# Layer 1's depthwise convolution on pairs of image rows, with its q, k and v written by four 32-column matmuls side by side

## The edit

The convolution works on pairs of image rows. One channel now fills a 64x64 block: two rows of 32 pixels in, two rows out, and three accumulating blocks (the pair before, the pair itself, the pair after) in place of five vertical taps. A matmul has 128 columns in place of 256, and a chunk has 48 matmuls in place of 40. To bring the two rows of a pair onto 64 partitions, the q, k, v matmuls write 32 channels of a half of the image each: four matmuls with 32 weight columns side by side, on different moving columns. The layout of channels and pixels follows this everywhere: x is stored by halves of rows, the turned tiles are written in another order of columns, the products are masked by eight small operations instead of one, the attention output is stored by eight transfers instead of two, the pointwise matrices are built for each tile with two halves. The tap table is longer and holds the edges as zeros, so that GpSimd's clearing is gone; a chunk's bands come in eight transfers instead of four.

```diff
-        tap = [sb(f"tap_band{i}", [P, 2, 2 * 5 * BAND]) for i in range(TBUF)]        # BAND = 68
+        tap = [sb(f"tap_band{i}", [P, 2, 4 * TAPW]) for i in range(TBUF)]            # TAPW = 3 * 72
...
                 def load_taps(m):
...
-                    for g in range(4):
-                        src = bass.AP(io["tap_table"].tensor, (m // CHUNKS * 4 + g) * TABLE + c * 10 * BAND,
-                                      [[1, 32], [TABLE // 2, 2], [1, 10 * BAND]])
-                        sp.dma_start(tap[m % TBUF][32 * g:32 * (g + 1)], src).then_inc(tap_in[m % TBUF], 16)
+                    u, c = m // CHUNKS, m % CHUNKS
+                    for part in range(8):
+                        g, r, row = part // 4, part // 2 % 2, 1 - part % 2
+                        table = ((g * UN + u) * 2 + row) * 2 * 32 * TAPW
+                        src = bass.AP(io["tap_table"].tensor, table + 4 * c * TAPW + 32 * r,
+                                      [[2, 16], [32 * TAPW, 2], [1, 4 * TAPW]])
+                        sp.dma_start(tap[m % TBUF][16 * part:16 * (part + 1)], src).then_inc(tap_in[m % TBUF], 16)
...
                 def qkv(u, b):
...
-                    for half in range(2):
+                    for s in range(2):
                         for t in range(CT):
                             for i, (wt, xt) in enumerate(((wh, xh), (wh, xl), (wl, xh))):
-                                last = nc.tensor.matmul(slot(key)[:, half, :], wt[u % 2][:, t, :],
-                                                        xt[m % 2][:, t, half * HALF:(half + 1) * HALF],
-                                                        start=(t == 0 and i == 0), stop=(t == CT - 1 and i == 2))
+                                columns = xt[m % 2][:, t, :].rearrange("p (a x n) -> p x a n", a=2, x=2)
+                                for q in range(4):
+                                    g, r = q // 2, q % 2
+                                    last = nc.tensor.matmul(slot(key)[32 * q:32 * (q + 1), s, :],
+                                                            wt[u % 2][:, t, 64 * g + 32 * s:64 * g + 32 * s + 32],
+                                                            columns[:, 1 - r],
+                                                            start=(t == 0 and i == 0), stop=(t == CT - 1 and i == 2))
...
                 def conv(u, c):
...
-                    pe.wait_ge(tap_cut, m + 1)
-                    bands = tap[m % TBUF][:].rearrange("p h (t k) -> p h t k", k=BAND)
-                    for il in range(2):
-                        for dy in range(5):
+                    pe.wait_ge(tap_in[m % TBUF], 128 * (m // TBUF + 1))
+                    for i in range(4):
+                        for d in range(3):
                             for g in range(2):
-                                for h in range(2):
-                                    lhsT = bands[64 * g:64 * (g + 1), h, 5 * il + dy, 0:2 * SIDE]
+                                for s in range(2):
+                                    lhsT = tap[m % TBUF][64 * g:64 * (g + 1), s, i * TAPW + d * TAPB:i * TAPW + d * TAPB + 64]
                                     last = nc.tensor.matmul(
-                                        slot(key)[64 * h:64 * (h + 1), g, il * 256:(il + 1) * 256], lhsT,
-                                        img[64 * g:64 * (g + 1), 16 * h + 2 * c + il, :, dy:dy + SIDE],
-                                        start=(dy == 0), stop=(dy == 4))
+                                        slot(key)[64 * s:64 * (s + 1), g, i * P:(i + 1) * P], lhsT,
+                                        img[64 * g:64 * (g + 1), s, 4 * c + i, :, d:d + PAIRS],
+                                        start=(d == 0), stop=(d == 2))
...
                 def store_att(half, j, b):
...
-                    pool.dma_start(io["att_high"][b, :, half * HT + j, :], ah[n % 2][:]).then_inc(a_stored[n % 2], 16)
-                    pool.dma_start(io["att_low"][b, :, half * HT + j, :], al[n % 2][:]).then_inc(a_stored[n % 2], 16)
+                    for name, src in (("att_high", ah), ("att_low", al)):
+                        for q in range(4):
...
+                            pool.dma_start(dst, rows).then_inc(a_stored[n % 2], 16)
...
                 def mask_kv(half, j, b):
...
-                    nc.vector.tensor_tensor(kv[:, half, b, :], ps_kv[:, 0:VK], mask[:], ALU.mult).then_inc(kv_masked, 1)
+                    for d in range(2):
+                        for a in range(2):
+                            src = 2 * d + a
+                            rows = slice(32 * src, 32 * (src + 1))
+                            for x in range(2):
+                                q = 2 * a + x
+                                last = nc.vector.tensor_tensor(kv[32 * q:32 * (q + 1), b, d, BK * q:BK * (q + 1)],
+                                                               ps_kv[rows, BK * src:BK * (src + 1)], mask[rows, :], ALU.mult)
+                    last.then_inc(kv_masked, 1)
```

More of the change, by code:

```diff
@@ L27 @@
 TAPS = 25
-BAND = 68
-TABLE = 32 * 5 * BAND
+TAPB = 72
+TAPW = 3 * TAPB
+TABLE = 2 * 32 * TAPW
 W_SCALE = 256.0
@@ L89, in norm_and_qkv @@
         dw = sb("w_depthwise", [P, 12, TAPS])
-        table = sb("tap_table", [P, 12, 5, BAND])
+        table = sb("tap_table", [P, 12, 2, TAPW])
         consts_in = sem("b_consts_in")
@@ L356, in fill_table @@
                     pool.wait_ge(table_cleared, 1)
-                    for g in range(4):
[L358 to L362, removed]
+                    for row in range(2):
+                        for pair in range(3):
+                            for to in range(2):
+                                dy = 2 * (pair - 1) + row - to
+                                if abs(dy) > 2:
+                                    continue
+                                first = pair * TAPB + 58 + to
+                                for e in range(5):
+                                    last = nc.gpsimd.tensor_copy(table[:, :, row, first + 2 * e], dw[:, :, 5 * (dy + 2) + 4 - e])
                     last.then_inc(table_filled, 1)
                     pool.wait_ge(table_filled, 1)
-                    for u in range(12):
-                        pool.dma_start(io["tap_table"][u * 4 * TABLE:(u + 1) * 4 * TABLE].rearrange("(c k) -> c k", c=P),
-                                       table[:, u].rearrange("p y k -> p (y k)")).then_inc(table_out, 16)
+                    for g in range(2):
+                        for u in range(12):
+                            dst = io["tap_table"][(g * 12 + u) * 2 * TABLE:(g * 12 + u + 1) * 2 * TABLE]
+                            pool.dma_start(dst.rearrange("(r c k) -> c r k", r=2, c=64), table[64 * g:64 * (g + 1), u]).then_inc(table_out, 16)
                     pool.dma_start(io["tap_table"][48 * TABLE:48 * TABLE + 64].rearrange("(c k) -> c k", c=4),
                                    table[0:4, 0, 0, 0:16]).then_inc(table_out, 16)
-                nc.gpsimd.memset(table[:].rearrange("p u y k -> p (u y k)"), 0.0).then_inc(table_cleared, 1)
+                nc.gpsimd.memset(table[:].rearrange("p u r k -> p (u r k)"), 0.0).then_inc(table_cleared, 1)
                 split(0, 0)
@@ L565, in upper, with by_half, in_rows @@
             return t[:].bitcast(BF16)[:, 2 * i * P + 1:2 * (i + 1) * P:2]
+        def by_half(t):
+            return t[:].rearrange("p (x y a) -> p y x a", x=2, y=16)
+        def in_rows(t):
+            return t[:].rearrange("p (y x a) -> p y x a", x=2, y=16)
         with nc.Block() as block:
@@ L1005, in linear_attention @@
     TBUF = 3
+    KTS = 2
+    PAIRS = SIDE // 2
+    BK = VK // 4
     with ExitStack() as ctx:
@@ L1011, in linear_attention @@
         wl = [sb(f"w_qkv1_low{i}", [P, CT, P], FP16) for i in range(2)]
-        pwb = sb("w_pointwise_blocks", [P, UN, P])
-        mask = sb("head_mask", [P, VK])
+        pwb = sb("w_pointwise_blocks", [P, 2, 2, P])
+        pwc = sb("w_pointwise", [P, 2, UN, D1])
+        heads = sb("heads", [P, HPT])
+        mask = sb("block_mask", [P, BK])
         ident = sb("ident1", [P, P])
         xh, xl = [[t[:, i] for t in keep["x_pair"]] for i in range(2)]
-        raw = [sb(f"qkv1_{i}", [P, N]) for i in range(2)]
-        img = sb("rows_of_x", [P, SIDE, B, PAD])
-        tap = [sb(f"tap_band{i}", [P, 2, 2 * 5 * BAND]) for i in range(TBUF)]
[L1019 to L1022, removed]
+        raw = [sb(f"qkv1_{i}", [P, 2, HALF]) for i in range(2)]
+        img = sb("pairs_of_rows", [P, 2, 32, B, PAIRS + 2])
+        tap = [sb(f"tap_band{i}", [P, 2, 4 * TAPW]) for i in range(TBUF)]
+        cx = sb("conv_of_x", [P, 2, 32, B * PAIRS])
+        cv = [sb(f"conv{i}", [P, 2, HALF]) for i in range(2)]
+        kT = [sb(f"k_relu_t{i}", [P, NB, P]) for i in range(KTS)]
         kTl = [sb(f"k_relu_t_back{i}", [P, NB, P]) for i in range(2)]
         vT = [sb(f"v_t{i}", [P, NB, VK]) for i in range(2)]
-        kv = sb("kv", [P, 2, B, VK])
+        kv = sb("kv_blocks", [P, B, 2, VK])
```

(93 more changed lines are left out.)

45 lines of the change are left out of this document (21 added, 24 removed).

## What the kernel has to compute

```python
qkv = jnp.einsum('oc,bchw->bohw', w_qkv, x)                       # 1536 channels
y = conv_general_dilated(qkv, w_dw, padding=[(2, 2), (2, 2)], feature_group_count=1536)   # 5x5, depthwise
agg = jnp.einsum('gok,bgkhw->bgohw', w_pw, y in groups of 8)      # pointwise, 8 x 8
q, k, v = heads of 8 channels of concat([qkv, agg]), q and k through relu
vk = jnp.einsum('bhdn,bhen->bhde', [v, 1], k)
out = jnp.einsum('bhde,bhen->bhdn', vk, q)
out = out[:, :, :-1] / (out[:, :, -1:] + 1e-15)
x = batch_norm(jnp.einsum('oc,bchw->bohw', w_proj, out)) + x
```

## The kernel as it stood

| what | us |
|---|---|
| median of 3 runs | 3861.43 (3854.28 to 3864.59) |
| profiled execution: own time, span | 3863.29, 3861.5 |
| TensorE busy in the span | 3420.9 |
| VectorE, ScalarE, GpSimd busy in the span | 2084.5, 1600.8, 1298.8 |
| stretch 2000 to 3400 us: TensorE, VectorE, ScalarE busy | 1373.4, 601.6, 436.1 of 1400 |

### Profiler output for the unedited kernel

The page is one execution under the profiler, slowest core; times in us unless marked ns, Lnnn a source line. Parts: engine busy times, 40 slices in busy tenths (PEclk is TensorE's granted clock), DMA queues, the critical chain, the costliest instruction groups (busy, mean ns, idle before and its releaser), DMA issues. The chain is left out here.

```text
span 3861.5 us, 72992 instructions
## 1 busy us (share of the span) xinstructions
PE 3420.9 (89%) x29584; PEld 2056.8 (53%) x29584; DVE 2084.5 (54%) x2899; ACT 1600.8 (41%) x1584; POOL 1298.8 (34%) x1040
## 2 busy tenths in 40 slices
PE   6999967888888888889699999999999999969991
PEld 3444424444444444445367766776667667744440
DVE  5666657787877878887222543255324633441114
ACT  4232316766666766677122332233223322311114
POOL 3010117888887878889100011001001100000001
PEclk9999978999999999999899999999999999989995
DMA  5333231112222121221687677668766786432337
GB/s 198 130 146 125 98 137 56 46 60 90 70 87 94 45 106 56 96 76 45 217 304 245 254 253 257 244 237 272 272 219 227 274 283 218 156 109 92 104 120 315
DMA packets 200300, 621.08 MB, mean 161 GB/s; under 512 B 22517, under 2 KB 78453, under 8 KB 172329
## 3 DMA queue, kind: packets, MB, share of 16 engines
q1 hardware_dynamic: 172032, 517.51, 38.6%
q0 software_dynamic: 27584, 98.57, 6.7%
q10 hardware_dynamic: 360, 0.37, 0.0%
HBM read 446.14 MB, written 169.86 MB: 160 GB/s over the span
## 5 line engine op out<-in xcount | busy, mean ns | idle before, releaser
L587 POOL TENSOR_TENSOR exp_lo<-exp 128x1024 bf16<-128x1024 f32 x512 | 1015.0, 2010 | 217.4 <-ACT exp L843 216.8
L898 DVE TENSOR_REDUCE max_parts<-ps_s 128x1 f32<-128x512 f32 x1024 | 655.2, 682 | 203.0 <-PE ps_s L678 195.9
L843 ACT ACTIVATE exp<-ps_x,score_scale 128x1024 f32<-128x1024 f32 x512 | 558.7, 1108 | 133.1 <-PE ps_x L700 124.8
L1253 PE MATMUL ps_x<-x_pair,w_qkv_high 128*128 128x512 f16 x1536 | 460.8, 382 | 32.6 <-DMA x_pair<-x_low 29.6
L678 PE MATMUL ps_s<-k_int,q_int 128*128 128x512 bf16 x1024 | 357.7, 400 | 82.0 <-DVE max_parts L898 51.6
L1284 PE MATMUL ps_x<-rows_of_x,tap_band 64*64 64x256 f32 x7680 | 427.4, 380 | 0.9 <-issue 0.9
L1476 DVE STREAM_TRANSPOSE conv<-conv_of_x 128x1024 f32<-128x1024 f32 x96 | 185.0, 1928 | 399.4 <-ACT conv_of_x L1410 397.4
L700 PE MATMUL ps_x<-q_int,k_int 128*128 128x512 bf16 x1024 | 321.7, 397 | 79.4 <-ACT x_high_stage L818 38.9
L1464 DVE STREAM_TRANSPOSE rows_of_x<-qkv 128x1024 f32<-128x1024 f32 x96 | 190.3, 1982 | 357.4 <-ACT qkv L1368 243.7
L1284 PEld LDWEIGHTS ps_x<-rows_of_x,tap_band 64*64 64x64 f32 x7680 | 318.0, 133 | 107.0 <-issue 4.7
L716 PE MATMUL ps_o<-v_int,exp 128*128 128x65 bf16 x4096 | 329.0, 196 | 40.8 <-DVE o_t L929 35.9
(11 more groups left out here) (156 smaller groups left out, 5274.3 us busy)
## 6 DMA issues: line engine op xcount, KB each, us to landing
x_pair<-x_high SPq DMA_DIRECT2D x96, 1024.0 KB, 5.1
x_pair<-x_low SPq DMA_DIRECT2D x96, 1024.0 KB, 8.1
tap_band<-tap_table_scr SPq DMA_DIRECT2D x384, 170.0 KB, 3.5
qk_scr<-qkv_stage SPq DMA_DIRECT2D x64, 512.0 KB, 2.6
k_relu_t_scr<-k_relu_t POOLq DMA_DIRECT2D x64, 512.0 KB, 7.3
k_relu_t_back<-k_relu_t_scr SPq DMA_DIRECT2D x64, 512.0 KB, 7.7
v_scr<-qkv_stage SPq DMA_DIRECT2D x32, 512.0 KB, 2.6
q_pair<-qk_scr SPq DMA_DIRECT2D x32, 512.0 KB, 4.6
```

The costliest lines, as they stand in the source:

```text
L587: nc.gpsimd.tensor_tensor(ex_lo[j][:], ex[j][:], ex[j][:].bitcast(BF16)[:, 1::2], ALU.subtract).then_inc(lo_made, 1)
L843: nc.scalar.activation(ex[j][:], flat(xslot(b, key, first)[:]), ACT.Exp, scale=keep["score_scale"][:]).then_inc(x_evac, 1)
L898: nc.vector.tensor_reduce(part[h % 2][:, u // 2, u % 2:u % 2 + 1], ps_s[u % 2][:], AX.X, ALU.max).then_inc(s_max, 1)
L1253: last = nc.tensor.matmul(slot(key)[:, half, :], wt[u % 2][:, t, :], xt[m % 2][:, t, half * HALF:(half + 1) * HALF], start=(t == 0 and i = ...
```

## Measured

The edit cost 4.5% of the run time.

The changed kernel takes 4034.43 us (median of 4 runs, 4027.07 to 4038.0) against 3863.01 us: a ratio of 1.0446, 95% interval 1.0424 to 1.0468. It is 171 us slower. The profiled execution has a span of 4034.0 us against 3861.5.

What follows compares the result with a forecast made beforehand. TensorE was taken to set the pace; 3861 - 119 (convolution phases) + 12 (q, k, v groups) + 29 (switches) + 10 (rest) = 3793 us. Predicted 3795 us, between 3730 and 3885: faster 0.74, same 0.06, slower 0.20.

Steps and rivals of the forecast that it cites:

- The step that failed: Convolution tap loads: three buffers give one chunk per 3.1 us or more; 25.5 us a phase, 119 us less in twelve.
- 680 KB for a chunk before: Convolution tap loads: a chunk's taps were put at about 885 KB after the change instead of 680 KB.
- the four 32-column matmuls run at once: q, k, v tiles: a group of four keeps one full matmul's 216 ns; 5 ns more a group allowed, 12 us.
- The feared case: q, k, v tiles: 32-column matmuls run only two at a time, about 500 us more, some 4290 us; slower overall 0.20.
- the convolution on pairs of rows: Convolution: groups of four 128-column matmuls at 122 ns make 23.4 us a phase, if the 64x64 loads keep up.
- 12 + 29 us: q, k, v tiles: 12 us over 2304 groups, plus 29 us for switching blocks twice in 96 steps, 0.15 us each.
- The allowance of 10 us for the rest: Beside TensorE's work: eight small mask operations for one, scattered stores and the longer tap table, 10 us allowed.

## Review

### Why the prediction was wrong

**The main cause.** The convolution runs in 12 phases of eight chunks, and a chunk's 885 KB of tap bands no longer arrive in the time of its matmuls. They come in transfers that each write 16 neighbouring partitions; in the fifth phase these keep the DMA engines 94% busy and move 123 GB/s, where the kernel before, writing 32 partitions a transfer, moved 140 GB/s at 53%. With the tap loads left out the changed kernel took 3738 us, so they cost 296 of its 4034 us, and turn a gain of 122 us into a loss of 171. With the 885 KB in four transfers of 32 partitions instead of eight of 16 it took 3879 us at 210 GB/s, so about half of the cost goes with the narrow transfers. The other half is demand: 885 KB in the 2.65 us of a chunk's matmuls would be 334 GB/s. That it is the destination, and not the number of issues or packets, is shown by two kernels that differ in it alone: with two issuing queues in both, spreading each transfer over every eighth partition moved 220 instead of 137 GB/s, at nearly the same packets and bytes, and took 3888 instead of 4081 us.

The Trainium skill, page "SBUF — State Buffer", section "Door 1: The DMA port swizzle", states that a transfer's rate goes by how many of 16 ports its partitions reach, with an asymptote of about 109 GB/s for partitions 0 to 15 and 218 for 0 to 31. These runs agree for 32 partitions (210 GB/s, engines 95% busy); narrow transfers that follow each other gave 123 to 152, above the page's single transfer.

**The step that failed.** The prediction took the time of a tap load as a delay: issues, plus the 3.5 us to landing read from the kernel before, shared among three buffers, 3.1 us a chunk and 25.5 us a phase. A phase took 42.7 us on average (512.8/12). The landing had been measured with DMA engines half idle and other transfers; the sum had no term for their rate. What it asked for, 885 KB in 3.1 us, is 285 GB/s; the transfers gave 130 on average over ten phases. The queue's issues, taken at 0.35 us from the row of an image's load, have a median of 0.42 us for a tap load, but they were not the limit: with every second transfer issued from GpSimd's queue, the five phases in which GpSimd has no stores of the attention output to issue first took 44.5 us on average, against 45.8 with one queue. (That kernel took 4081 us: its loss lies in the seven other phases, where GpSimd's tap loads stood behind those stores.) A small slip in the sum: its 680 KB for a chunk before is counted in units of 1024 bytes, its 885 KB in thousands; in thousands the kernel before loads 696 KB.

**Right: the four 32-column matmuls run at once.** The q, k and v matmuls were forecast to keep their time although each is cut into four. In the changed kernel 23 groups of four start within 4.97 us, from

```profile
2570.28 0.61 PE L1262 MATMUL ps_x<-x_pair,w_qkv_high 128*32 128x512 f16 x8
...
2575.25 0.39 PE L1262 MATMUL ps_x<-x_pair,w_qkv_low 128*32 128x512 f16 x4
```

that is 216 ns a group, what one full matmul took before. The feared case, two at a time and about 4290 us, did not come.

**Right: the convolution on pairs of rows.** The forecast was 23.4 us of matmuls a phase, from the time of the pointwise matmuls; with the loads left out eleven of the twelve phases took 21.2 to 23.1 us, 21.2 where TensorE was busy throughout at a granted clock of 1.00. The first took 26.7.

**Right in kind, mis-sized: switching and the rest.** The prediction allowed 12 + 29 us for the q, k, v tiles and the switches between 32-column and whole blocks. With the tap loads left out the eleven stretches between the phases are 23.2 us longer than before, 2.1 us each. A switch took 0.10 us and not the 0.15 allowed (medians: 0.32 instead of 0.22 us from the last q, k, v group to the matmuls behind it, 1.88 instead of 1.78 from the start of 16 pointwise matmuls to the first group); two switches in each of 88 steps are then some 18 of the 23.2 us, an estimate from these medians. The allowance of 10 us for the rest met 14.7 us at the two ends.

**Not foreseen: the loads behind the taps.** With the loads in, the stretches grew by 70.3 us, 47 us more than without. Images, weights and the stored k stand behind the taps on the same queue. The first image after a phase was asked for 7.0 us after the phase's end in the median (5.4 to 14.3), against 5.3 in the kernel before and without the loads. In the stretches TensorE is idle for 54 us, against 24 without the loads: it waited 9.2 us for images, against none, and 16.1 us for the k read back, against 6.8; for 13.1 us before q, k, v matmuls the profile shows no cause. The remaining 17 us are busy time, 990.7 against 973.5 us, with a granted clock of 0.95 to 0.97 in four of the stretches, where without the loads it is 0.99 or 1.00 in all.

**Left open.** With the source rows set apart and made contiguous, and the narrow destination kept, the kernel took 3969 us (one timed run): the form of the source costs something too. Whether that is the overlap of the rows or the shorter packets was not tried. Why the changed kernel's own phases differ, from 35.8 to 48.8 us, was not tried either.

### What to carry to other kernels

When TensorE's work in a stage shrinks, put the stage's bytes over its new time beside the rate that the same transfers reach with full DMA engines; a time to landing from engines that are half idle gives no rate, and neither does dividing GB/s by the busy share. Cutting a transfer into narrower ones is not neutral: look at the partitions that each one writes, and at how many issues its queue must make. A load that becomes late also delays whatever stands behind it on its queue, and a load moved to another engine's queue waits for whatever that engine issues first.

### What the hardware showed that was not expected

A second issuing queue hardly helps transfers with a narrow destination: in the fifth phase 128 GB/s instead of 123, 45.5 us instead of 48.8. An issue on SyncE's queue with a destination of every eighth partition took 593 ns (median) against 423 for neighbouring partitions. The DMA engines show as 94 to 102% busy at 123, 152 and 210 GB/s alike: a full share says that they are held, not that much is moved. Six phases of the changed kernel in which GpSimd stored the attention output meanwhile show it too: 155 to 204 GB/s in all, at the same 94 to 100%.
